# Graph network and expert layer on one core: the roots and the row scaling of the edge layout moved and shared with ScalarE, and the last attention chunk split, with one gathered column in 102 fetched by SyncE

## The chip, the cores and the metric

The kernel runs on one core of one Trainium2 chip. The metric is the device time of one execution in microseconds (us). Three executions of the kernel before gave 6281.04, 6293.95 and 6295.19 us; their median is 6293.95 us. Engines: PE is TensorE, DVE is VectorE, ACT is ScalarE, POOL is GpSimd, SP is SyncE.

## The reference

Node features x (12500 x 256) and 200000 edges (src, dst), sorted by dst, come in. First a graph network: LayerNorm of x, two graph convolutions, and a batch norm whose result is added to x:

```
src, dst = edges and one loop for each node
dinv = rsqrt(number of edges that end at a node)
h = segment_sum((h @ W)[src] * dinv[src] * dinv[dst], dst) + b     # twice: 256 -> 512 -> 256
x = x + gamma * (h - mean) * rsqrt(var + 1e-5) + beta
```

Then a mixture of experts on the LayerNorm of that. Its gate is a graph attention with 4 heads of 4 experts, over 131072 other edges (unsorted) and a loop for each node; its experts are four dense networks:

```
e = leaky_relu(a_src[src] + a_dst[dst]);  ee = exp(e - segment_max(e, dst))
agg = segment_sum(h[src] * ee / segment_sum(ee, dst), dst)         # 16 numbers a node
scores = mean over heads of LayerNorm(agg);  gates = softmax of the best two of four
out = x + sum over experts of gate * (gelu(x @ W1[e] + b1[e]) @ W2[e] + b2[e])
```

## The kernel before

The program is a row of stages; between two of them all engines meet at a barrier. Nodes lie in 98 windows (NW) of 128, one node to a partition; Z holds the 98 x 256 features of each partition in SBUF.

1. `find_degrees` finds the number of edges of each node and takes the row means off Z. ACT sums the squares.
2. `lay_out` (lines 774 to 981) makes what the convolutions read: for each of 1563 tiles of 128 sorted edges the window it adds to, the list of sources `idx`, the node within the window `lo_f`, and the table of scaled features in DRAM that is gathered from. DVE does nearly all of it, in this order: the count chain (windows' edge counts, scans, `row_i`, lines 874 to 914); the roots (lines 915 to 919: degrees and row variances through one ACT square root, `inverse_root`); seven `scale_rows` (line 532), each on a group of 14 windows, 128 x 3584 numbers, after each of which SP stores the group to the table (line 845); four chunks of 416 tiles (lines 922 to 928), where PE's two products for a chunk (lines 969, 970) wait until DVE has read the chunk before them; the feed lists (lines 929 to 944); and a loop over 13 blocks of 128 tiles (lines 947 to 955), where DVE makes two 128 x 128 tiles (`back_f`), PE transposes them (line 979) and DVE copies both results out, one block after another. POOL gathers 13 blocks of dst rows (line 859) as soon as `row_i` is there; DVE waits for all of them ahead of the block loop.
3. `convolve_and_sort`, `between`, `convolve` do the two convolutions. POOL issues 1544 indirect gathers of 128 rows in each; every 64th tile is fetched by SP and ACT instead, one DMA for each row, with the row's number loaded into a register (line 1067).
4. `batch_norm` ends the graph network and writes the tables for what follows.
5. `attend` (lines 1945 to 2321). Attention: 143572 edges (131072 and the loops), sorted by dst, lie as 1122 columns (SC) of 128. They are taken in 11 chunks (CHUNKS) of 102 columns (CW). POOL issues one gather for each column (line 2020) into one of three buffers (DEEP), and reuses a buffer once DVE has weighed the chunk in it. DVE handles a chunk in 11 pieces (`piece`: gaps, running maxima and 20 running sums, by scans along the columns), ACT takes one exponential of it (line 2064) and stores its sums (line 2058). Experts: 49 groups of two windows; PE turns x, multiplies by W1, ACT applies gelu, PE multiplies by W2, and DVE adds the bias (line 2273). SP waits for the fourth bias addition of a group, stores it to `made` (line 2046) and then loads the inputs for two groups on (line 2050). The pieces of the first ten chunks lie between DVE's expert work, from group `begins_at(k)` on; the pieces of the last chunk come behind the last group. Then the sums that cross partitions are carried over in a short chain that begins with `tail`, ends in one scatter, and needs all chunks stored.
6. `combine` reads the sums at each node's end, makes the gates, and mixes x and the four experts' outputs.

Of the kernel before, what the change touches and what calls it, by code (L numbers as in the profile page):

```python
# [22 lines left out]
P = 128  # L23
N = 12500
D = 256
# [747 lines left out]

def lay_out(nc, c, ps, Z, deg, dinv, rstd, table, src_rows, dst_rows, idx, lo_f, win_row, feed, freed, lone_list):
# [10 lines left out]
    with ExitStack() as ctx:  # L785
# [35 lines left out]
        back_f = sb("back_f", [P, 2, 2, P])  # L821
        turned = ps[:, 4:6, 0:2 * P].rearrange("p s (f q) -> p s f q", q=P)
# [8 lines left out]
        lone_t = sb("lone_t", [LONE_ROUNDS, P], I32)  # L831
        s_lone, s_begin, s_kept = (sem(x) for x in ("lone", "begin", "kept"))
        with nc.Block() as block:
            @block.sync
            def _(sp):
# [7 lines left out]
                for g in range(GROUPS):  # L843
                    sp.wait_ge(s_z, g + 1)
                    sp.dma_start(node_rows(table, g * GW, GW), group(Z, g)).then_inc(s_t, 16)
# [18 lines left out]
            def _(dve):  # L864
# [8 lines left out]
                v.memset(got_src[:, whole_blocks, :], 0).then_inc(s_blank, 1)  # L873
                me.did(v.memset(zero_r[:, :], 0.0))
# [40 lines left out]
                me.did(v.tensor_scalar(both[:, 0, :], deg[:, :], 1.0, None, ALU.add))  # L915
                me.link(v.tensor_scalar(both[:, 1, :], rstd[:, :], 1.0 / D, EPS, ALU.mult, ALU.add))
                inverse_root(nc, dve, me, both[:, :, :], root[:, :, :], inv[:, :, :], s_ask, s_root, 1)
                me.did(v.tensor_copy(dinv[:, :], both[:, 0, :]))
                me.link(v.tensor_tensor(rstd[:, :], both[:, 0, :], both[:, 1, :], ALU.mult))
                for g in range(GROUPS):  # L920
                    scale_rows(nc, Z, rstd, s_z, g)
                for q in range(ntb // chunk):
                    at = slice(q * chunk, (q + 1) * chunk)
                    dve.wait_ge(s_rowd, q + 1)
                    me.did(v.tensor_scalar(win_row[:, at], ps[QUADRANT:QUADRANT + 1, 3, 0:chunk], float(NW - 1), None, ALU.min))
                    me.link(v.tensor_tensor(row_of[:, :], ps[0:1, 2, 0:chunk], step_f[0:1, at], ALU.add))
                    dve.sem_inc(s_win)
                    me.link(v.tensor_scalar(row_n[:, at], row_of[:, :], float(rows_of - 1), None, ALU.min))
# [16 lines left out]
                dve.wait_ge(s_src, 32)  # L945
# [12 lines left out]
            def _(pe):  # L958
# [6 lines left out]
                for q in range(ntb // chunk):  # L965
                    at = slice(q * chunk, (q + 1) * chunk)
                    if q:
                        pe.wait_ge(s_win, q)
                    nc.tensor.matmul(ps[:, 3, 0:chunk], c["ones"][0:NW, :], after[0:NW, at], start=True, stop=True)
                    nc.tensor.matmul(ps[0:1, 2, 0:chunk], down[0:NW, 1:2], after[0:NW, at], start=True,  # L970
                                     stop=True).then_inc(s_rowd, 1)
                pe.wait_ge(s_passed, 1)
                nc.tensor.matmul(ps[:, 1, 0:sets], c["ones"][0:NW, :], passed[0:NW, :], start=True, stop=True).then_inc(s_sum, 1)
                for b in range(blocks):
                    pe.wait_ge(s_bf, b + 1)
                    if b >= 2:
                        pe.wait_ge(s_out, b - 1)
                    for f in range(2):
                        m = nc.tensor.transpose(turned[:, b % 2, f, :], back_f[:, b % 2, f, :], c["ident"][:, :])
# [958 lines left out]
CHUNKS = SC // CW  # L1938
# [9 lines left out]
def attend(nc, c, ps, table, idx, same, ends, hist, places, place, xn, W1, b1, W2, b2, made):  # L1948
# [5 lines left out]
    assert CHUNKS * CW == SC and begins_at(CHUNKS - 2) + 2 < groups  # L1954
    with ExitStack() as ctx:
# [50 lines left out]
        s_made = [sem("made0"), sem("made1")]  # L2006
        by_row = places.rearrange("(p n) d -> p n d", n=SC)
        with nc.Block() as block:
            @block.gpsimd
            def _(pool):  # L2010
# [23 lines left out]
            def _(sp):  # L2034
# [4 lines left out]
                with nc.allow_non_contiguous_dma(reason="bias vectors onto partitions"):  # L2039
                    sp.dma_start(b1c[:, :, :], b1.rearrange("e (k p) -> p e k", p=P)).then_inc(s_w, 16)  # L2040
                sp.dma_start(b2r[:, :, :].rearrange("p e d -> p (e d)"),
                             b2.rearrange("(a e) d -> a (e d)", a=1).to_broadcast([P, NE * D])).then_inc(s_w, 16)
                for k in range(groups):
                    s = k % 2
                    sp.wait_ge(s_copied, (k + 1) * NE)
# [9 lines left out]
            def _(act):  # L2055
                def store(k):
                    act.wait_ge(s_row, k + 1)
                    act.dma_start(by_row[:, k * CW:(k + 1) * CW, :], rows[:, k % 2, :, :]).then_inc(s_st[k % 2], 16)

                def exponents(k):  # L2060
# [3 lines left out]
                    nc.scalar.activation(expo[:, k % 2, :, :, :], gaps[:, k % 2, :, :, :], ACT.Exp).then_inc(s_exp, 1)  # L2064
                chunk = 0
                for k in range(groups):
                    for e in range(NE):
# [10 lines left out]
                        if chunk < CHUNKS - 1 and k == begins_at(chunk) + 1 and e == 0:  # L2078
# [3 lines left out]
                exponents(chunk)  # L2082
# [74 lines left out]
            def _(dve):  # L2157
# [3 lines left out]
                def by_head(x):  # L2161
                    return x[:, :, None].to_broadcast([P, CW, HEADS])

                def by_expert(x):
                    return x[:, :, :, None].to_broadcast([P, CW, HEADS, NE])
# [4 lines left out]
                def part(k):  # L2170
                    return slice(k * CW, (k + 1) * CW)

                def take_own(k):

                    dve.wait_ge(s_got[k], 16 * CW)
                    me.link(v.tensor_tensor(own[:, :, :], got[:, k % DEEP, :, CH:ROW], by_head(begins[:, part(k)]), ALU.mult))
                    for h in range(HEADS):
                        before = first_dst[:, CH + h:CH + h + 1] if k == 0 else adst[:, 1 - k % 2, CW - 1, h:h + 1]
                        me.did(v.tensor_tensor_scan(adst[:, k % 2, :, h], same[:, part(k)], own[:, :, h], before,
# [3 lines left out]
                def take_most(k):  # L2183

                    s, o = k % 2, 1 - k % 2
                    me.link(v.tensor_tensor(own[:, :, :], got[:, k % DEEP, :, HG:CH], adst[:, s, :, :], ALU.add))
                    me.link(v.scalar_tensor_tensor(e_of[:, :, :], own[:, :, :], 0.2, own[:, :, :], ALU.mult, ALU.max))
                    if k:
                        me.did(v.tensor_copy(most[:, s, 0, :], most[:, o, CW, :]))
                    for h in range(HEADS):  # L2190
                        before = -BIG if k == 0 else most[:, o, CW, h:h + 1]
                        me.did(v.tensor_tensor_scan(most[:, s, 1:CW + 1, h], fresh[:, part(k)], e_of[:, :, h], before,
# [428 lines left out]
```

## Time and profile before

| | us |
|---|---|
| median of three executions | 6293.95 |
| the profiled execution | 6278.15 |
| its span, first to last instruction | 6276.4 |
| PE busy | 4241.8 (68%) |
| POOL busy | 4285.4 (68%) |
| DVE busy | 3314.8 (53%) |
| ACT busy | 645.2 (10%) |
| lay_out, from 193.6 to 289.2 | 95.6 |
| attend, from 4592.8 to 6044.4 | 1451.6 |

The busy share of an engine is its busy time over the span. PE and POOL both have 68%, but not in the same stages, so these numbers alone don't say what a stage waits for; the rows below are read stage by stage. Times within a stage are counted from the span's start.

### The profile page before, as it was taken

The numbers are of one execution on the slowest core, as the hardware profiler recorded it, in microseconds if no ns is written. First come the engines' busy times: TensorE is split into PE (matmuls) and PEld (weight loads), VectorE is DVE, ScalarE is ACT, GpSimd is POOL, SyncE is SP. The second block draws the span as 40 slices with busy tenths as digits, with TensorE's granted clock in tenths as the row PEclk, the third lists the DMA queues.
The fourth block names the chain that finished last, engine by engine and source line by source line (L and its number), as shares of the span: only waits on it lengthen the run. The fifth ranks groups of instructions, "written<-read, shape, count | busy, mean of one in ns | idle before, by whom it ended". The sixth has DMA issues, their size and how long they took to land. (4 is left out here: it accounts for less than half of the span.)

```text
span 6276.4 us, 89530 instructions
## 1 busy us (share of the span) xinstructions
PE 4241.8 (68%) x16383; PEld 3301.4 (53%) x16384; DVE 3314.8 (53%) x6619; ACT 645.2 (10%) x1572; POOL 4285.4 (68%) x4440
## 2 busy tenths in 40 slices
PE   0255565556655686666666666667789999999926
PEld 0143444444444464444444444445678888888825
DVE  4666665566565565566666666667812222222236
ACT  2000000000000010000000000000532222222214
POOL 6477777777777725777777777774057777777752
PEclk6577778787778788777778788778679999999968
DMA  3333333333333333333333333333532222222259
GB/s 123 112 110 105 106 106 106 106 106 107 106 106 114 106 98 107 108 108 107 108 107 107 107 108 107 107 106 108 164 109 52 68 69 67 68 60 76 60 180 353
DMA packets 372233, 679.83 MB, mean 108 GB/s; under 512 B 99269, under 2 KB 242428, under 8 KB 370409
## 3 DMA queue, kind: packets, MB, share of 16 engines
q0 software_dynamic: 190912, 424.12, 24.9%
q1 hardware_dynamic: 156658, 216.62, 10.2%
q10 hardware_dynamic: 24278, 35.42, 1.6%
q14 instruction: 322, 2.63, 0.1%
q8 instruction: 63, 1.03, 0.1%
HBM read 544.27 MB, written 133.16 MB: 108 GB/s over the span
## 5 line engine op out<-in xcount | busy, mean ns | idle before, releaser
L1020 POOL DMA_INDIRECT v_got<-rows,gnn_idx x1544 | 1459.8, 945 | 608.7 <-issue 470.3
L1020 POOL DMA_INDIRECT u_got<-rows,gnn_idx x1544 | 1490.9, 966 | 470.4 <-issue 470.4
L1541 PE MATMUL ps<-u_got,u_hot 128*128 x3328 | 1151.9, 508 | 799.1 <-issue 366.0
L1254 PE MATMUL ps<-v_got,v_hot 128*128 x3328 | 1139.4, 505 | 673.4 <-DVE Z L1224 336.2
L1541 PEld LDWEIGHTS ps<-u_got,u_hot 128*128 128x128 f32 x3328 | 802.2, 252 | 1143.2 <-issue 1003.3
L2020 POOL DMA_INDIRECT a_got<-rows,ffn_idx x1122 | 1079.5, 962 | 341.9 <-issue 341.9
L1254 PEld LDWEIGHTS ps<-v_got,v_hot 128*128 128x128 f32 x3328 | 800.8, 251 | 942.4 <-issue 803.3
L1350 DVE TENSOR_TENSOR Z<-Z,ps 128x256 f32 x1664 | 698.8, 420 | 784.1 <-PE ps L1541 602.5
L1224 DVE TENSOR_TENSOR Z<-Z,ps 128x256 f32 x1664 | 698.8, 420 | 714.3 <-PE ps L1254 532.7
L2123 PE MATMUL ps<-a_xt,a_w 128*128 128x256 f32 x3136 | 703.3, 380 | 8.7 <-DMA a_b2r<-in_L_ffn_b 8.7
L2134 PE MATMUL ps<-a_w,a_hid 128*128 128x256 f32 x3136 | 700.8, 379 | 0.0
L2273 DVE TENSOR_TENSOR a_y<-ps,a_b2r 128x512 f32<-128x512 f32 x196 | 135.5, 691 | 1070.1 <-PE ps L2134 986.8
L2123 PEld LDWEIGHTS ps<-a_xt,a_w 128*128 128x128 f32 x3136 | 594.9, 191 | 86.9 <-DMA a_b2r<-in_L_ffn_b 9.1
L2134 PEld LDWEIGHTS ps<-a_w,a_hid 128*128 128x128 f32 x3136 | 597.2, 190 | 79.7
L2075 ACT ACTIVATE a_hid<-ps,a_b1c 128x256 f32<-128x256 f32 x784 | 327.4, 470 | 1027.0 <-PE ps L2123 1026.8
L1333 DVE TENSOR_TENSOR u_hot<-ps,gnn_lo 128x512 f32<-128x512 f32 x416 | 284.0, 683 | 3.1 <-ACT ps L1565 1.2
L1194 DVE TENSOR_TENSOR v_hot<-ps,gnn_lo 128x512 f32<-128x512 f32 x416 | 282.8, 680 | 3.4 <-ACT ps L1171 3.4
L1867 ACT ACTIVATE b_sq<-Z 128x512 f32<-128x512 f32 x49 | 30.5, 629 | 2007.0 <-DVE Z L1838 1994.4
L2011 POOL IOTA a_node_i<- 128x98 int32 x1 | 0.2, 210 | 271.9 <-POOLq L122 271.9
L1209 DVE TENSOR_TENSOR v_hot_lo<-ps,dst_lo 128x640 bf16<-128x640 f32 x208 | 169.8, 817 | 0.0
L1585 ACT COPY u_upper<-ps 128x512 f32<-128x512 f32 (+1 forms) x18 | 9.8, 547 | 1496.2 <-PE ps L1551 1448.0
L675 POOL DMA_INDIRECT d_near<-in_dst,d_row_i x98 | 119.3, 1218 | 59.2 <-DVEq L718 29.6
(408 smaller groups left out, 2859.2 us busy)
## 6 DMA issues: line engine op xcount, KB each, us to landing
made<-a_y SPq DMA_DIRECT2D x49, 1024.0 KB, 4.6
g_y<-made SPq DMA_DIRECT2D x49, 1024.0 KB, 14.7
u_got<-rows ACTq DMA_DIRECT2D x1728, 1.0 KB
v_got<-rows ACTq DMA_DIRECT2D x1728, 1.0 KB
u_got<-rows,gnn_idx POOLq DMA_INDIRECT x1544
v_got<-rows,gnn_idx POOLq DMA_INDIRECT x1544
u_got<-rows SPq DMA_DIRECT2D x1344, 1.0 KB
v_got<-rows SPq DMA_DIRECT2D x1344, 1.0 KB
```

The lines of the kernel that those rows point to most:

```text
L1020: nc.gpsimd.indirect_dma_start(out=got[:, g % SLOTS * QT + j, :], out_offset=None, in_=table, in_offset=bass.IndirectOffsetOnAxis(ap=idx[: ...
L1194: nc.vector.tensor_tensor(hot[:, s % 4, :, :], steps[:, None, :].to_broadcast([P, QT, P]), lo_f[:, bass.ds(k * QT, QT), None].to_broadcast ...
L1209: nc.vector.tensor_tensor(hot_lo[:, s // 2 % 2, :, :], steps[:, None, :].to_broadcast([P, CT, P]), dst_lo[:, at, None].to_broadcast([P, CT ...
L1224: nc.vector.tensor_tensor(z, z, part[:, s % 2, j:j + 1, :], ALU.add).then_inc(s_add, 1)
L1254: m = nc.tensor.matmul(part[:, s % 2, j, :], hot[:, s % 4, j, :], got[:, bass.ds(slots[j], 1), :], start=True, stop=True)
L1333: v.tensor_tensor(hot[:, k % 4, :, :], steps[:, None, :].to_broadcast([P, QT, P]), lo_f[:, k * QT:(k + 1) * QT, None].to_broadcast([P, QT, ...
L1350: v.tensor_tensor(z, z, part[:, k % 2, j:j + 1, :], ALU.add).then_inc(s_add, 1)
L1541: m = nc.tensor.matmul(part[:, k % 2, j, :], hot[:, k % 4, j, :], got[:, bass.ds(slots[j], 1), :], start=True, stop=True)
L2020: nc.gpsimd.indirect_dma_start(out=got[:, k % DEEP, j, :], out_offset=None, in_=table, in_offset=bass.IndirectOffsetOnAxis(ap=idx[:, at:at ...
L2075: m = nc.scalar.activation(hid[:, e % 2, f, :, :], up[:, g, a, :, :], ACT.Gelu, bias=b1c[:, e, f:f + 1])
L2123: m = nc.tensor.matmul(up[:, g, a, :, :], w1[:, e, q, f * P:(f + 1) * P], xt[:, s, q, :, :], start=(q == 0), stop=(q == KC - 1))
L2134: m = nc.tensor.matmul(yp[:, e % 2, t, :], hid[:, e % 2, f, t, :], w2[:, e, f, :], start=(f == 0), stop=(f == FC - 1))
```

## The change

In `lay_out`, DVE takes the roots and the scaling of group 0 ahead of the count chain. ACT scales groups 1, 3 and 5, with one activation for each window; DVE keeps 2, 4 and 6, behind the count chain. SP stores the groups in the order 0, 1, 3, 5, 2, 4, 6. PE's products for the 416-tile chunks go to two pairs of banks by turns. In the block loop ACT makes the source half and copies it out, DVE does the node half, and four `back_f` buffers let both run ahead of PE.

In `attend`, the last chunk of 102 columns becomes two, of 60 and 42, both behind the last group. In each of the ten full chunks POOL leaves out the last column; SP fetches its 128 rows with one DMA each, in four parts of 32, one part ahead of SP's wait in each of four expert groups. SP gets the row numbers from ten small DMAs that put a column of `idx` on one partition.

```diff
+TURNS = 4
+BY_ACT = (1, 3, 5)
+BY_DVE = (0, 2, 4, 6)
+STORE_ORDER = (0, 1, 3, 5, 2, 4, 6)
@@ lay_out
-        turned = ps[:, 4:6, 0:2 * P].rearrange("p s (f q) -> p s f q", q=P)
+        turned = ps[:, 4:8, 0:P].rearrange("p (f s) q -> p s f q", f=2)
...
@@ scalar
                 take_root(nc, act, both[:, :, :], root[:, :, :], s_ask, s_root, 1)
+                act.wait_ge(s_scale, 1)
+                for g in BY_ACT:
+                    for w in range(g * GW, (g + 1) * GW):
+                        m = nc.scalar.activation(Z[:, w, :], Z[:, w, :], ACT.Copy, scale=rstd[:, w:w + 1])
+                    m.then_inc(s_z_act, 1)
+                act.wait_ge(s_src, 32)
+                def source(b):
+                    nc.scalar.copy(back_f[:, b % TURNS, 0, :], got_src[:, b, :]).then_inc(s_bf_act, 1)
+                for b in range(TURNS):
+                    source(b)
+                for b in range(blocks):
+                    act.wait_ge(s_tr, b + 1)
+                    nc.scalar.copy(idx[:, b * P:(b + 1) * P], turned[:, b % 2, 0, :]).then_inc(s_out_act, 1)
+                    if b + TURNS < blocks:
+                        source(b + TURNS)
...
@@ vector: both, inverse_root, dinv, rstd now stand here, ahead of the count chain
+                dve.sem_inc(s_scale)
+                scale_rows(nc, Z, rstd, s_z, BY_DVE[0])
                 me.did(v.memset(zero_r[:, :], 0.0))
...
-                for g in range(GROUPS):
+                for g in BY_DVE[1:]:
                     scale_rows(nc, Z, rstd, s_z, g)
...
+                for b in range(TURNS):
+                    node(b)
                 for b in range(blocks):
-                    if b >= 2:
-                        dve.wait_ge(s_tr, b - 1)
-                    v.tensor_copy(back_f[:, b % 2, 0, :], got_src[:, b, :])
-                    v.tensor_scalar(back_f[:, b % 2, 1, :], got_dst[:, b, :], node_c[:, b:b + 1], None,
-                                    ALU.subtract).then_inc(s_bf, 1)
                     dve.wait_ge(s_tr, b + 1)
-                    v.tensor_copy(idx[:, b * P:(b + 1) * P], turned[:, b % 2, 0, :])
                     v.tensor_copy(lo_f[:, b * P:(b + 1) * P], turned[:, b % 2, 1, :]).then_inc(s_out, 1)
+                    if b + TURNS < blocks:
+                        node(b + TURNS)
@@ tensor
-                    if q:
-                        pe.wait_ge(s_win, q)
-                    nc.tensor.matmul(ps[:, 3, 0:chunk], c["ones"][0:NW, :], after[0:NW, at], start=True, stop=True)
+                    if q >= 2:
+                        pe.wait_ge(s_win, q - 1)
+                    nc.tensor.matmul(ps[:, 3 + q % 2 * 4, 0:chunk], c["ones"][0:NW, :], after[0:NW, at], start=True, stop=True)
...
@@ attend
+SHORT = (60, 42)
+WIDTHS = (CW,) * (SC // CW - 1) + SHORT
+CHUNKS = len(WIDTHS)
+LONG = CHUNKS - len(SHORT)
+LONE_GROUPS = 4
...
@@ gpsimd
-                    for j in range(CW):
-                        at = k * CW + j
+                    for j in range(CW - 1 if k < LONG else WIDTHS[k]):
+                        at = sum(WIDTHS[:k]) + j
@@ sync
+                    for k in range(LONG):
+                        at = (k + 1) * CW - 1
+                        sp.dma_start(listed[0:1, k * P:(k + 1) * P].rearrange("a (p b) -> a p b", b=1),
+                                     idx[:, at:at + 1].bitcast(I32)).then_inc(s_listed, 16)
+                sp.wait_ge(s_listed, 16 * LONG)
+                def lone_rows(k, part):
+                    if part == 0 and k >= DEEP:
+                        sp.wait_ge(s_use, k - DEEP + 1)
+                    each = P // LONE_GROUPS
+                    for p0 in range(part * each, (part + 1) * each, TOGETHER):
+                        nodes = nc.values_load_multi_w_load_instructions(
+                            listed[0:1, k * P + p0:k * P + p0 + TOGETHER], ...)[1]
+                        for p, node in enumerate(nodes):
+                            sp.dma_start(got[p0 + p:p0 + p + 1, k % DEEP, CW - 1, :], table[bass.ds(node, 1), :]).then_inc(s_lone[k % DEEP], 16)
+                lone_at = {k * 9 // 2 + part: (k, part) for k in range(LONG) for part in range(LONE_GROUPS)}
                 for k in range(groups):
                     s = k % 2
+                    if k in lone_at:
+                        lone_rows(*lone_at[k])
                     sp.wait_ge(s_copied, (k + 1) * NE)
...
@@ vector
-                    dve.wait_ge(s_got[k], 16 * CW)
+                    w = WIDTHS[k]
+                    dve.wait_ge(s_got[k], 16 * (CW - 1 if k < LONG else w))
+                    if k < LONG:
+                        dve.wait_ge(s_lone[k % DEEP], (k // DEEP + 1) * (16 * P))
...
-                assert chunk == CHUNKS - 1
-                for n in range(11):
-                    piece(chunk, n)
+                assert chunk == LONG
+                for chunk in range(LONG, CHUNKS):
+                    for n in range(11):
+                        piece(chunk, n)
```

The other edits give each operation on a chunk its width `w` in place of CW.

## Rows read from the trace of the kernel before

**Rows 1.** Busy time by engine in two windows: PE, PEld, DVE, ACT, POOL, clock, DMA.

```profile
193.60:289.20 95.60, 25.70 (x54) 8.50 (x54) 72.75 (x127) 1.65 (x2) 33.23 (x15) 0.50 0.47 153
4594.00:5989.40 1395.40, 1378.37 (x6468) 1215.24 (x6468) 314.14 (x628) 363.22 (x816) 1059.86 (x1102) 0.99 0.26 68
```

**Rows 2.** Timeline of the layout, DVE: start, us, engine, line, operation.

```profile
194.34 0.14 DVE L874 MEMSET t_zero_r<- 128x98 f32 x1
...
211.66 0.20 DVE L915 TENSOR_SCALAR t_both<-deg 128x98 f32<-128x98 f32 x1
...
215.79 26.71 DVE L532 TENSOR_TENSOR Z<-Z,rstd 128x3584 f32<-128x3584 f32 x7
...
258.22 1.01 DVE L930 TENSOR_SCALAR tables<-t_step_i 1x1664 int32<-1x1664 int32 x1
...
268.31 0.21 DVE L950 CAST t_back_f<-t_got_src 128x128 f32<-128x128 int32 x1
...
288.90 0.28 DVE L955 COPY gnn_lo<-ps 128x128 f32<-128x128 f32 x1
```

**Rows 3.** Timeline, POOL's gathers of dst rows, first and eighth.

```profile
208.06 1.30 POOL L859 DMA_INDIRECT t_got_dst<-dst_rows,t_row_i  x1 [12.50 <-DVEq L904]
...
217.02 3.49 POOL L859 DMA_INDIRECT t_got_dst<-dst_rows,t_row_i  x1 [0.30 <-issue]
```

**Rows 4.** Line 845, SP's seven stores of the table.

```profile
DMA to landing us min/median/max: 7.0/12.2/15.9
```

**Rows 5.** Timeline: one chunk's wait, one transposition, an ACT copy, ACT scalings.

```profile
247.18 0.58 DVE L925 TENSOR_SCALAR tables<-ps 1x416 int32<-1x416 f32 x1 [2.94 <-PE ps L970]
...
287.97 0.69 PE L979 MATMUL ps<-ident,t_back_f 128*128 128x128 f32 x2 [0.91 <-DVE t_back_f L951]
...
290.05 0.27 ACT L1565 COPY ps<-iota_f 128x128 f32<-128x128 f32 x1 [77.61 <-PEq L122]
...
4459.11 2.07 ACT L1872 ACTIVATE Z<-Z,b_less,b_rstd 128x256 f32<-128x256 f32 x4 [8.95 <-DVEq L1818]
```

**Rows 6.** Timeline of the end of the attention.

```profile
5989.43 0.69 DVE L2273 TENSOR_TENSOR a_y<-ps,a_b2r 128x512 f32<-128x512 f32 x1 [2.76 <-PE ps L2134]
...
6017.31 0.58 DVE L2176 TENSOR_TENSOR a_own<-a_got,a_begins 128x408 f32<-128x408 f32 x1 [27.20 <-DMA a_got<-rows,ffn_idx]
...
6024.80 1.86 DVE L2211 TENSOR_TENSOR a_msg<-a_got,a_expo 128x1632 f32<-128x1632 f32 x1 [0.49 <-ACT a_expo L2064]
...
6034.22 0.33 ACTq L2058 DMA_DIRECT2D places<-a_rows  x1
...
6038.67 0.41 ACT L2088 ACTIVATE a_links<-a_links 20x256 f32<-20x256 f32 x1 [13.91 <-DMA places<-a_rows]
```

**Rows 7.** POOL's gathers of the attention: min/median/max ns, first and last start.

```profile
L2020 POOL DMA_INDIRECT a_got<-rows,ffn_idx x1122: 940/944/2532, 4594.7 to 6015.0; - x187
```

**Rows 8.** Groups of the page: busy us, mean ns, idle before them.

```profile
L1020 POOL DMA_INDIRECT u_got<-rows,gnn_idx x1544 | 1490.9, 966 | 470.4 <-issue 470.4
L2020 POOL DMA_INDIRECT a_got<-rows,ffn_idx x1122 | 1079.5, 962 | 341.9 <-issue 341.9
```

**Rows 9.** Timeline, the gather that stood beside DVE's line 2211.

```profile
5924.57 2.51 POOL L2020 DMA_INDIRECT a_got<-rows,ffn_idx  x1 [0.30 <-issue]
```

**Rows 10.** Timelines of DMA issues by SP and ACT.

```profile
7.31 0.59 ACTq L645 DMA_DIRECT2D d_next<-in_dst  x1
...
298.93 31.23 SPq L1067 DMA_DIRECT2D u_got<-rows  x27
...
3033.42 36.91 ACTq L1067 DMA_DIRECT2D v_got<-rows  x72
...
4595.03 7.91 SPq L2040 DMA_DIRECT2D a_b1c<-in_L_ffn_b  x1
4602.99 5.35 SPq L2041 DMA_DIRECT2D a_b2r<-in_L_ffn_b  x1
...
4643.84 0.47 SPq L2050 DMA_DIRECT2D a_xin<-xn  x1
```

More of the change, by code:

```diff
@@ L842, in _ @@
                 sp.dma_start(lone_list, lone_t[:, :]).then_inc(s_kept, 16)
-                for g in range(GROUPS):
-                    sp.wait_ge(s_z, g + 1)
+                for g in STORE_ORDER:
+                    if g in BY_ACT:
+                        sp.wait_ge(s_z_act, BY_ACT.index(g) + 1)
+                    else:
+                        sp.wait_ge(s_z, BY_DVE.index(g) + 1)
                     sp.dma_start(node_rows(table, g * GW, GW), group(Z, g)).then_inc(s_t, 16)
@@ L1953, in attend @@
     groups = NW // XT
-    assert CHUNKS * CW == SC and begins_at(CHUNKS - 2) + 2 < groups
+    assert sum(WIDTHS) == SC and begins_at(LONG - 1) + 2 < groups
     with ExitStack() as ctx:
@@ L2006, in attend, with part @@
         s_made = [sem("made0"), sem("made1")]
+        listed = sb("listed", [1, LONG * P], I32)
+        s_listed, s_pass = sem("listed"), sem("pass")
+        s_lone = [sem(f"lone{k}") for k in range(DEEP)]
         by_row = places.rearrange("(p n) d -> p n d", n=SC)
+        def part(k):
+            return slice(sum(WIDTHS[:k]), sum(WIDTHS[:k + 1]))
         with nc.Block() as block:
@@ L2057, in store @@
                     act.wait_ge(s_row, k + 1)
-                    act.dma_start(by_row[:, k * CW:(k + 1) * CW, :], rows[:, k % 2, :, :]).then_inc(s_st[k % 2], 16)
+                    act.dma_start(by_row[:, part(k), :], rows[:, k % 2, 0:WIDTHS[k], :]).then_inc(s_st[k % 2], 16)
                 def exponents(k):
@@ L2077, in _ @@
                             m.then_inc(s_hid, 1)
-                        if chunk < CHUNKS - 1 and k == begins_at(chunk) + 1 and e == 0:
+                        if chunk < LONG and k == begins_at(chunk) + 1 and e == 0:
                             exponents(chunk)
                             chunk += 1
-                assert chunk == CHUNKS - 1
-                exponents(chunk)
+                assert chunk == LONG
+                for chunk in range(LONG, CHUNKS):
+                    exponents(chunk)
                 store(chunk)
@@ L2218, in sum_up @@
                     for r in range(lo, hi):
                         h = (r if r < HEADS else (r - HEADS) // NE)
-                        new = expo[:, s, 1, :, h] if r < HEADS else msg[:, :, r - HEADS]
-                        before = 0.0 if k == 0 else rows[:, o, CW - 1, r:r + 1]
-                        me.did(v.tensor_tensor_scan(rows[:, s, :, r], expo[:, s, 0, :, h], new, before, ALU.mult, ALU.add))
+                        new = expo[:, s, 1, 0:w, h] if r < HEADS else msg[:, 0:w, r - HEADS]
@@ L2223, in sum_up @@
+                        before = 0.0 if k == 0 else rows[:, o, WIDTHS[k - 1] - 1, r:r + 1]
+                        me.did(v.tensor_tensor_scan(rows[:, s, 0:w, r], expo[:, s, 0, 0:w, h], new, before, ALU.mult, ALU.add))
                     me.settle()
@@ L2276, in _ @@
                             take_turned(k + 1)
-                        if chunk < CHUNKS - 1 and k >= begins_at(chunk):
+                        if chunk < LONG and k >= begins_at(chunk):
                             n = (k - begins_at(chunk)) * NE + e
@@ L2281, in _ @@
                                 chunk += 1
-                assert chunk == CHUNKS - 1
-                for n in range(11):
-                    piece(chunk, n)
+                assert chunk == LONG
+                for chunk in range(LONG, CHUNKS):
+                    for n in range(11):
+                        piece(chunk, n)
                 s = chunk % 2
@@ L2292, in widen @@
                                              four[:, :, None].to_broadcast([P, HEADS, n])))
-                widen(tail[:, 0, :], most[:, s, CW, :])
-                me.did(v.tensor_copy(tail[:, 1, :], rows[:, s, CW - 1, 0:CH]))
+                widen(tail[:, 0, :], most[:, s, WIDTHS[chunk], :])
+                me.did(v.tensor_copy(tail[:, 1, :], rows[:, s, WIDTHS[chunk] - 1, 0:CH]))
                 me.link(v.tensor_scalar(tail[:, 2, :], whole[:, 0:1].to_broadcast([P, CH]), -1.0, BIG, ALU.add, ALU.mult))
```

84 lines of the change are left out of this document (46 added, 38 removed).

## The prediction

> **What bounds the kernel now.** I read the busy time in windows first, then the timeline of the two stages that are edited, then the rows of single operations. In the layout [rows 1] DVE is busy 73 of 95.6 us, everyone else far less. The reader is to see in [rows 2] that DVE's rows run nearly without a gap from 194.3 to 289.2: the count chain to 211.7, the roots to 215.8, seven scalings to 242.5, four chunks to 258.2, the feed lists to 268.3, thirteen blocks to 289.2. What DVE no longer does there comes off the stage. In the attention PE is busy 1378 of 1395 us until the last group [rows 1], so it looks like the bound; but its last result is added at 5989.4, and DVE then sits 27.2 us for a gather [rows 6]. POOL issues without a stop from 4594.7 to 6015.9 [rows 7], 1.27 us a gather (0.962 busy and 0.305 of issue, [rows 8]). So POOL ends this stage, and behind it stands all of the last chunk's work on DVE, 6017.31 to 6034.22 = 16.9 us. The two convolutions are untouched, so they should only move.
>
> **Layout, part by part.** All times are those of the trace, the sums are differences.
> *Scalings.* Seven take 26.71 us [rows 2], 3.82 each. Three go to ACT: DVE saves 11.4. ACT's nearest row scales 128x256 four times in 2.07 us, 0.52 each [rows 5], so 14 windows cost 7.2 and three groups 21.7. ACT can begin when the roots are done, near 199, and ends near 221, while DVE still has its own groups until 231: hidden. Without that cover the excess over 231 would count.
> *Roots.* Moved, not removed: 4.1 us (211.66 to 215.79). The square root may have to wait for ACT's start-up; I take 4.3, cost 0.2, between 0 and 1.5.
> *The gathers of dst rows.* The move pushes `row_i` back by the roots and one scaling, 8.1 us: the first gather goes from 208.1 to 216.2 [rows 3]. Three fit in before the other scalings, three at 3.8 us (3.49 and 0.30 of issue, the pitch beside a scaling, [rows 3]) during them, seven at 1.25 after 231: the last ends near 240; the last gather of the attention took 1.4 from its end to DVE's start (6014.97 + 0.94 to 6017.31, [rows 6, 7]), so data near 242. DVE asks for them at 251: hidden by 9 us.
> *Stores.* The last is issued at 231 instead of 242.5; the slowest of the seven took 15.9 to land [rows 4], so 247 against an end near 260: hidden.
> *Chunks.* Before, 242.5 to 258.2 = 15.7 us, 4.65 each: the scalings end at 242.5 and DVE comes to the second chunk at 247.18, after 2.94 idle for PE [rows 5]. DVE's own part is thus 1.71, of which some 1.3 stands ahead of the hand-over to PE (two instructions of 0.58), which leaves 3.3 for PE. With two pairs of banks the first two products wait ready at 231.2; the third is ready 1.3 + 3.3 later, the fourth 3.3 after that, and DVE needs 1.7 more: 9.6. Saved 6.0 (between 4 and 9).
> *Blocks.* Before 20.9 us (268.31 to 289.18), 1.6 a block. Now ACT has two copies a block (0.27 each, [rows 5]) and DVE two (0.28 and a little less). PE's pair takes 0.69 [rows 5], and with two result buffers the round from a transposition to the one that reuses its buffer, about 0.69 + 0.29 + 0.1 = 1.1, serves two blocks: 0.55. I take 0.65 a block and 1.0 to start, 9.5 us; the ends are 6.8 (0.45 a block) and 15.3 (no overlap, 1.1 a block). Saved 11.4 (5.6 to 14.1).
> *Sum:* 11.4 - 0.2 + 6.0 + 11.4 = 28.6 us, the stage then ending near 260.6 instead of 289.2.
>
> **Attention, part by part.**
> *POOL* issues ten gathers fewer. Beside no DVE work of a chunk one costs 0.944 + 0.305 = 1.25 [rows 7, 8]: 12.5 us off its end.
> *DVE's chunk of 60* now runs from 5990.1, when the last expert result is added, while POOL issues its last ten gathers; before, DVE was idle there. [Rows 9] show a gather stretched to 2.51 us beside a DVE product of 1.85. Over the stage that is 962 - 944 = 18 ns on 1122 gathers, 20 us, or 2.0 per chunk, nearly all in the ten that overlap. For 60 of 102 columns: +1.2 us.
> The Trainium skill bears on this ("SBUF — State Buffer", section "SBUF: two separate sides"): VectorE and GpSimd share a port pair as an exclusive lock held for a whole instruction, which a VectorE operation with two SBUF inputs can take too. Taken literally for every operation of this chunk, the delay would be much more than the trace's 2 us a chunk; that is the fourth rival. The trace agrees for the large operations ([rows 3, 9]) only.
> *The wait* then ends at 6017.3 - 12.5 + 1.2 = 6006.0.
> *Is DVE free by then?* A two-input operation takes 0.58 us for 408 numbers and 1.86 for 1632 [rows 6]: 1.05 ns a number and 0.15 fixed. The 16.9 us of a full chunk are some 37 instructions in a row, so about 5.5 fixed and 11.4 that go with the columns. 60 columns: 5.5 + 6.7 = 12.2, DVE done at 6002.3, before 6006.0: hidden, with 3.7 to spare. 42 columns: 5.5 + 4.7 = 10.2 (7.0 if nothing were fixed, 16.9 if all were). The last store is issued at 6016.2 instead of 6034.2: 18.0 saved.
> *The last store* has 42 columns instead of 102; before, it was waited for 6038.67 - 6034.22 = 4.4 us. I take 0.8 less, 0 to 2.
> *SP.* ACT issues 72 such row fetches, register loads included, in 36.9 us: 0.51 each [rows 10]. A part of 32 is 16.4 us, in an expert group of 28 us (1378/49, [rows 1]). It begins right behind SP's input load (4643.84 for the first group, [rows 10]) and so ends some 10 us before SP is wanted again: hidden. Behind SP's wait stand the store to `made` and the input load for two groups on; PE reads that load half a group later, so 9 more us of delay (14 less the landing) would still cost nothing. A chunk's four parts end before DVE takes the chunk: part 3 of chunk k is fetched in group 4.5k + 3, `begins_at(k)` is 4.5k + 4.5 or more.
> *The ten index loads*, 128 numbers of 4 bytes each: the nearest rows are 0.59 us (124 such numbers) and 7.91 (2048 of them, behind large loads) [rows 10]. I take 0.6, the row with the same count: 6 us, plus the first part 16.4. SP is through with the load of that row at 4602.9 and has one more large load to issue, so from about 4608: done near 4631, before 4643. The upper end is the third rival's condition.
> *Sum:* 18.0 + 0.8 = 18.8 us. `combine` should only start earlier.
>
> **Total.** 28.6 + 18.8 = 47.4 us. The profiled execution took 6278.15 (span 6276.4), so its like would take 6230.8, span 6229. It lies 15.8 under the median of the three runs; those four executions average 6287.1, which I take as the likelier base for a new median: 6239.7, say 6240.
>
> **The rivals.**
> *1. The layout waits for its gathers.* If DVE holds each of the 13 up by 3.8 us, their data are there at 216.2 + 49.4 + 1.4 = 267 instead of 242, and the blocks begin 16 us late: 6256. For: seven rows had this pitch [rows 3]. Against: only three scalings are left behind them. Chance 0.09.
> *2. SP's fetches slow POOL's.* The gathers of the first convolution, beside the same kind of fetches, have a mean of 966 ns against 944 [rows 7, 8]. 22 ns on 1112 gathers is 24 us: 6264. Against: that stage has much other DVE work. Chance 0.07.
> *3. The index loads hold SP.* At 7.91 us each, SP is free at 4608 + 79 + 16 = 4704 instead of 4644, less the slack PE is some 50 us late; it would end at 6039, and 22.4 us of both short chunks follow: 6062 against 6034. 28 lost, 28.6 won in the layout: 6287, no change. Chance 0.05.
> *4. The chunk of 60 holds the last gathers* in full, ten of its 12 us: the wait ends near 6015: 6249. Chance 0.05.
> *5. Slower: SP cannot keep up.* If a fetch costs what [rows 10] give for SP in the first convolution, 31.23/27 = 1.16 us (waits included), a part with store and load takes 37.9 us against 28. Forty groups then go at SP's pace; PE gets its inputs of group 45 near 4615 + 1520 + 5 = 6140, has some 4.5 groups left, 6265, and ends with 22 us of chunks at 6288: 254 late, net 225: 6512. It decides from (28.0 - 0.9)/32 = 0.85 us a fetch. Against: 0.51 without waits. Chance 0.04.
>
> **How the numbers follow.** The forecast, that both stages give what the sum says, has 0.70. Its own range: the terms' bounds (6 on the blocks, 3 on the chunks and 3 to 6 on the tail, not all at once) and the spread of the runs before (6281 to 6295), so 6226 to 6254. The range for 8 in 10 goes on to rivals 1, 2 and 4: 6224 to 6264. What a measurement can tell is 0.3%, 19 us: faster means below 6275. Forecast and rivals 1, 2 and 4 lie there, 0.91; rival 3 is within, 0.05; rival 5 slower, 0.04.
>
> **What would show it.** In the changed profile: the next stage's first row near 261; ACT's scalings over before 231; no DVE idle time ahead of the first block; block pitch near 0.65. In the attention, which begins 28.6 earlier: DVE's last wait near 4 us instead of 27, the store behind it 18 us sooner after the stage's start; the group pitch of PE still 28.0; SP's row fetches at 0.51; POOL's mean still near 0.96; `combine` as long as before. The forecast is wrong if PE waits for an input load, if DVE waits for SP's rows, if POOL's mean rises by over 10 ns, or if the convolutions change their length by more than a few us.

## The result, and the profile after

The changed kernel took 6245.32 us (median of 6 runs, 6239.09 to 6248.71), the kernel before, beside it, 6294.76 (6 runs, 6281.04 to 6297.45): ratio 0.9923, 95% interval [0.991, 0.9935]. That is 49.4 us less; 47.4 were predicted, and 6240 for the median.

The profiled execution took 6242.93 us, span 6241.2. I cut both spans at three rows that SP issues in every version: its first load of the layout, the first list load of the convolution behind it, and the first weight load of the attention; a fourth is `combine`'s first vector load. The last column is the same kernel profiled a second time, on another chip (the tenth experiment).

| stretch, us | before | after | after, second profile |
|---|---|---|---|
| layout | 193.91 to 290.03 = 96.1 | 194.49 to 262.81 = 68.3 | 192.75 to 261.19 = 68.4 |
| two convolutions and what lies between | 4302.8 | 4309.1 | 4302.4 |
| attention | 4592.78 to 6055.28 = 1462.5 | 4571.89 to 6020.00 = 1448.1 | 4563.55 to 6008.06 = 1444.5 |
| combine | 221.1 | 221.2 | 222.2 |
| span | 6276.4 | 6241.2 | 6230.3 |

In the layout, the timeline of the changed kernel (start, us, engine, line, operation, in brackets the idle time before it and what ended it) answers to [rows 2, 3, 5]. DVE first:

```profile
194.86 1.22 DVE L900 TENSOR_SCALAR t_both<-deg 128x98 f32<-128x98 f32 x1
194.92 1.21 DVE L901 TENSOR_SCALAR t_both<-rstd 128x98 f32<-128x98 f32 x1
...
220.80 11.49 DVE L532 TENSOR_TENSOR Z<-Z,rstd 128x3584 f32<-128x3584 f32 x3
232.32 0.58 DVE L953 TENSOR_SCALAR tables<-ps 1x416 int32<-1x416 f32 x1
...
236.98 0.58 DVE L953 TENSOR_SCALAR tables<-ps 1x416 int32<-1x416 f32 x1 [1.18 <-PE ps L999]
...
253.24 0.87 DVE L976 TENSOR_SCALAR t_back_f<-t_got_dst,t_node_c 128x128 f32<-128x128 int32 x4 [1.21 <-DMA t_got_dst<-dst_rows,t_row_i]
```

ACT's share and PE's blocks:

```profile
199.99 16.86 ACT L865 ACTIVATE Z<-Z,rstd 128x256 f32<-128x256 f32 x42 [3.41 <-DVEq L905]
253.67 7.94 PE L1011 MATMUL ps<-ident,t_back_f 128*128 128x128 f32 x26 [12.04 <-DVE t_back_f L976]
```

And POOL's gathers of dst rows, the second to the fourth and the last:

```profile
218.80 1.75 POOL L885 DMA_INDIRECT t_got_dst<-dst_rows,t_row_i  x1 [0.30 <-issue]
220.85 12.26 POOL L885 DMA_INDIRECT t_got_dst<-dst_rows,t_row_i  x1 [0.30 <-issue]
233.41 0.95 POOL L885 DMA_INDIRECT t_got_dst<-dst_rows,t_row_i  x1 [0.30 <-issue]
...
246.00 1.96 POOL L885 DMA_INDIRECT t_got_dst<-dst_rows,t_row_i  x1 [0.30 <-issue]
```

The reader is to see three things: the pitch of the blocks fell from 1.6 us to 0.61; one gather lasted 12.26 us, from 0.05 us behind the start of DVE's three scalings (11.49 us together) to 0.82 us behind their end; and DVE had to wait for the gathered rows after all, 1.21 us. Before, beside seven scalings from 215.79 to 242.50, POOL's rows were these: a gather that began 0.02 us ahead of the first scaling took its usual 0.94, and each of the seven behind it got through near the end of one scaling:

```profile
215.77 0.94 POOL L859 DMA_INDIRECT t_got_dst<-dst_rows,t_row_i  x1 [0.31 <-issue]
217.02 3.49 POOL L859 DMA_INDIRECT t_got_dst<-dst_rows,t_row_i  x1 [0.30 <-issue]
220.81 3.50 POOL L859 DMA_INDIRECT t_got_dst<-dst_rows,t_row_i  x1 [0.30 <-issue]
224.62 3.50 POOL L859 DMA_INDIRECT t_got_dst<-dst_rows,t_row_i  x1 [0.30 <-issue]
```

In the attention the rows that answer to [rows 6] are these. DVE goes from the last expert result straight into the chunk of 60, and waits 8.25 us for the chunk of 42, where it waited 27.20 for the chunk of 102:

```profile
5969.04 0.69 DVE L2339 TENSOR_TENSOR a_y<-ps,a_b2r 128x512 f32<-128x512 f32 x1 [2.76 <-PE ps L2199]
5969.65 0.40 DVE L2241 TENSOR_TENSOR a_own<-a_got,a_begins 128x240 f32<-128x240 f32 x1
...
5977.55 4.39 DVE L2288 TENSOR_TENSOR_SCAN a_rows<-a_expo,a_rows,a_msg 128x60 f32<-128x60 f32 x16
5990.19 0.33 DVE L2241 TENSOR_TENSOR a_own<-a_got,a_begins 128x168 f32<-128x168 f32 x1 [8.25 <-DMA a_got<-rows,ffn_idx]
```

SP's queue in the first expert group of the stage: ten index loads, a part of 32 rows, then the store and the input load of the group. The gap of 10.6 us between the end of the rows and the store is SP's slack:

```profile
4588.09 6.38 SPq L2087 DMA_DIRECT2D a_listed<-ffn_idx  x10
4596.89 15.51 SPq L2103 DMA_DIRECT2D a_got<-rows  x32
4623.05 0.40 SPq L2110 DMA_DIRECT2D made<-a_y  x1
4623.50 0.46 SPq L2114 DMA_DIRECT2D a_xin<-xn  x1
```

### The profile page after: what moved, and what is told of

Same layout as the page of the kernel before. It is cut to its first block and busy times, and to the rows that moved or that the text cites. A ratio compares the mean times of both kernels' runs of the same rounds, so it can differ in the third digit from the quotient of the medians.

```text
span 6241.2 us, 93642 instructions
## 1 busy us (share of the span) xinstructions
PE 4225.0 (68%) x16383; PEld 3278.1 (53%) x16384; DVE 3307.5 (53%) x6627; ACT 668.8 (11%) x1641; POOL 4286.2 (69%) x4430
## 5 line engine op out<-in xcount | busy, mean ns | idle before, releaser
L1286 PE MATMUL ps<-v_got,v_hot 128*128 x3328 | 1123.0, 498 | 703.0 <-SPq L1119 360.2
L1286 PEld LDWEIGHTS ps<-v_got,v_hot 128*128 128x128 f32 x3328 | 785.5, 247 | 970.0 <-issue 834.4
```

What stands on the lines that cost most here:

```text
L1286: m = nc.tensor.matmul(part[:, s % 2, j, :], hot[:, s % 4, j, :], got[:, bass.ds(slots[j], 1), :], start=True, stop=True)
```

## The experiments

Four on one chip, three rounds; the kernel before took 6282.16 there (6275.17 to 6288.56).

**Layout alone.** The diff's hunks in `lay_out`, the attention as before.

```diff
+BY_ACT = (1, 3, 5)
+BY_DVE = (0, 2, 4, 6)
...
 CW = 102
 CHUNKS = SC // CW
```

> The layout's part of the change alone; the attention as before. My theory: the two parts lie in stages that never overlap, so this part alone takes the layout from 96 to 69 us and nothing else moves: 27 to 28 us below the kernel before. In the profile the layout's gathers of dst rows stand still through DVE's three scalings in a row and land about 1 us after DVE wants them. Rival: the layout change also costs in the stages behind it (in the changed kernel the two convolutions and the batch norm together were 6 us longer, and POOL's mean gather 3 ns longer); then this kernel shows that too: the convolutions' gathers at 949 ns median again, and only some 21 us below before.

Measured: 6253.17, ratio 0.9954 [0.9937, 0.997], 29.0 less. The layout took 68.5 us, the gather of 12.26 us and a wait of 1.35 were there again. The rival's sign was there too: the convolutions' gathers had a median of 949 ns, and the stretch of the convolutions took 4310.4 us, 7.7 more than before. But the time was not 21 us below before, and this profiled execution (6264.26) is the slowest of the kernel's four. Kernels with the same layout had 946 or 947 in three other profiles below, and the split alone, with the layout as before, had 949. The rival is refuted; the 949 does not come from the layout.

**Attention alone.** The other half, layout as before.

```diff
-CHUNKS = SC // CW
+SHORT = (60, 42)
+WIDTHS = (CW,) * (SC // CW - 1) + SHORT
```

> The attention's part of the change alone; the layout as before. My theory: 18 to 19 us below the kernel before when both executions have the same gather time (ten gathers 12.5, the shorter tail 6.5, the shorter last store 1.6, less 1 to 2 for gathers stretched beside DVE's chunk of 60). Rival: SP's 1280 row fetches lengthen POOL's gathers by 3 ns each (947 against 944 in the changed kernel): then this kernel's attention gathers have a higher median than its own convolution gathers by more than the kernel before has, and the gain is 14 to 15.

Measured: 6262.19, ratio 0.9973 [0.9962, 0.9983], 20.0 less. The stage took 1445.5 us, 17.0 less than before, and DVE waited 3.78 us for the chunk of 42. The halves add up: 29.0 + 20.0 = 49.0, against 49.4 for both at once on the first chip. Neither is seen to hide or feed the other.

**The split alone**: the attention alone, with all columns gathered by POOL again.

```diff
-                    for j in range(CW - 1 if k < LONG else WIDTHS[k]):
+                    for j in range(WIDTHS[k]):
```

> Attention: only the last chunk is split into 60 and 42; POOL gathers all 1122 columns, SP fetches none. My theory: POOL still ends at the same place, DVE's tail behind the last gather falls from 16.9 to 10.5, the last store lands 1.6 sooner, and the chunk of 60, which now stands some 12 us ahead of the last gather, costs POOL 1 us: 6 to 8 us below before. Rival (the split is only worth something with the shorter gather chain): under 2 us.

Measured: 6273.06, ratio 0.9985 [0.9975, 0.9994], 9.1 less; 6 to 8 were expected. DVE still waited 20.70 us, for the chunk of 42. The profiled execution was the slowest of the ten (6283.85), with gathers of 947 ns in the attention; its stage took 1459.6 us. The unchanged attention of the layout alone, also with 947, took 1469.2: 9.6 less for the split, like against like.

**SP's column alone**: the attention alone, with the last chunk whole.

```diff
-SHORT = (60, 42)
+SHORT = (CW,)
```

> Attention: SP fetches the last column of the first ten chunks, the last chunk stays whole (102 columns). My theory: POOL ends ten gathers, 12.5 us, sooner and the tail of 16.9 stays: 12 to 13 us below before, and with the split alone it adds up to the whole attention part. Rival (SP's fetches slow POOL's gathers by 3 ns each): 9 us.

Measured: 6270.01, ratio 0.9982 [0.9973, 0.9992], 12.1 less; DVE waited 13.42 us for the whole chunk. 9.1 + 12.1 = 21.2, against 20.0 together. Gathers had a median of 944 ns here and in the attention alone, both with SP's fetches, and 947 with the split alone, which has none. Their means were 963 and 965 ns, against 962 before and 967 with the split alone. SP's fetches are not seen to slow POOL.

Four more, three rounds; before took 6282.6 (6275.17 to 6297.42).

**The shares of the layout**: the changed kernel with chunk loop and block loop taken back.

```diff
-                    nc.tensor.matmul(ps[:, 3 + q % 2 * 4, 0:chunk], ...
+                    nc.tensor.matmul(ps[:, 3, 0:chunk], ...
...
-                nc.scalar.copy(idx[:, b * P:(b + 1) * P], turned[:, b % 2, 0, :]).then_inc(s_out_act, 1)
...
+                    v.tensor_copy(idx[:, b * P:(b + 1) * P], turned[:, b % 2, 0, :])
```

> The changed kernel with two parts of the layout taken back: the chunk loop on one pair of banks again, and the block loop as before (DVE alone, two buffers). Roots first, ScalarE's three groups and the whole attention stay. My theory gives the layout three separate terms: chunks 6.0 us, blocks 11.4 us, scalings the rest (27.8 measured for all, so 10.4). Then this kernel's chunk stretch on DVE is 15.6 us long again and the blocks take 20.1, the layout is 68.6 + 6.0 + 11.4 = 86 us, and the time about 6282 - 20 - 10.4 = 6251. Rival: the terms hide one another (the dst rows' gathers, held behind the scalings, set the start of the blocks in any case): then the chunks are worth nothing, the gathers land where they did, and the layout is 80 us and the time 6245.

Measured: 6248.52, ratio 0.9946 [0.993, 0.9963], 34.1 less. The layout took 192.21 to 277.59 = 85.4 us, so roots and scalings bring 10.7, chunks and blocks 17.1 together. The timeline of that kernel has the old pitch of 4.65 and 1.60 us:

```profile
230.05 0.58 DVE L942 TENSOR_SCALAR tables<-ps 1x416 int32<-1x416 f32 x1
...
234.70 0.58 DVE L942 TENSOR_SCALAR tables<-ps 1x416 int32<-1x416 f32 x1 [2.94 <-PE ps L987]
...
257.02 0.29 DVE L971 CAST gnn_idx<-ps 128x128 uint32<-128x128 f32 x1 [0.78 <-PE ps L996]
...
258.62 0.29 DVE L971 CAST gnn_idx<-ps 128x128 uint32<-128x128 f32 x1 [0.78 <-PE ps L996]
```

The rival (terms that hide one another: 80 us) is refuted.

**ScalarE scales five groups.**

```diff
-BY_ACT = (1, 3, 5)
-BY_DVE = (0, 2, 4, 6)
+BY_ACT = (1, 3, 5, 4, 6)
+BY_DVE = (0, 2)
```

> The changed kernel with ScalarE scaling five of the seven groups (1, 3, 5, 4, 6) and DVE two (0 and 2), one of them behind the count chain. ScalarE: 70 x 0.40 = 28 us from 200 to 228, DVE loses 2 x 3.83 = 7.7 us ahead of the chunks. Theory: the first gather of dst rows was held 12.26 us only because three scalings stood back to back, so it takes about 4.6 us now, the last gather is issued near 238.5 and its rows land 7 us later at 245.5 to 248; DVE asks at 252.0 - 7.7 = 244.4. The layout ends 5 to 7.7 us sooner: 61 to 64 us, and the time is about 6282 - 49 - 6 = 6227 where the changed kernel on this chip would be 6233. Rival: the first gather is long for a reason of its own (first use of the indices, the queue): then it still takes 12 us, the rows land at 253 and the gain is 0.

Measured: 6228.29, ratio 0.9913 [0.9897, 0.993], 54.3 less. The held gather shrank to 4.66 us, as expected, and DVE started the blocks at 245.79 instead of 253.24:

```profile
220.82 4.66 POOL L885 DMA_INDIRECT t_got_dst<-dst_rows,t_row_i  x1 [0.30 <-issue]
...
245.79 0.88 DVE L976 TENSOR_SCALAR t_back_f<-t_got_dst,t_node_c 128x128 f32<-128x128 int32 x4 [1.34 <-DMA t_got_dst<-dst_rows,t_row_i]
```

But the layout took 65.3 us, 3.0 less and not 5 to 7.7. I had named no price for what came next. SP's waits in this kernel (us in total, times, longest), between 193 and 263, show it:

```profile
SPq L849 <- DVE t_lone_t L939: 21.2, 1, 21.2
SPq L840 <- DMA rows<-Z: 10.8, 1, 10.8
...
SPq L840 <- PEq L840: 0.2, 1, 0.2
```

SP ended its stage waiting for the landing of the table's stores, with PE done (0.2; in the changed kernel this row reads 3.9). These seven stores keep the DMA engines full for some 40 us. This is the engines' busy share in tenths, in 40 slices from 195 to 263 (1.7 us each):

```profile
DMA  5910000000000199999999999999999999998001
```

The first of the stores stands in SP's queue behind the small list's store, which waits 21.2 us for the count chain, though group 0 is scaled at 203.9.

**SP fetches two columns** in the last seven wide chunks.

```diff
+COLS = tuple(2 if k >= 3 else 1 for k in range(LONG)) + (0,) * len(SHORT)
...
-                    for j in range(CW - 1 if k < LONG else WIDTHS[k]):
+                    for j in range(WIDTHS[k] - COLS[k]):
```

> The changed kernel, with SP fetching two columns instead of one in the last seven of the ten wide chunks (7 x 128 rows more). Theory: POOL's gathers still end the stage (DVE waited 8.25 us for the chunk of 42); seven gathers fewer are 7 x 1.27 = 8.9 us, so the wait goes to nearly nothing and the time falls by 8 us, to about 6225 on this chip; 64 rows take SP 31 us for each part, over a group's 29, but the 4 parts have 4.5 groups. Rival 1: SP comes late with the made stores and the loads of x, the expert layer's loop waits for it, and the stage is longer by up to 10 us. Rival 2: SP's extra transfers slow POOL's gathers: their median over 944 to 947 ns and the gain gone.

Measured: 6423.3, ratio 1.0229 [1.0212, 1.0246], 140.7 us slower than before, and so 190 slower than the changed kernel. It is the first rival of the expectation, which had put it at up to 10 us. SP's queue, in a group with 32 rows and in the first two with 64:

```profile
4922.97 15.50 SPq L2106 DMA_DIRECT2D a_got<-rows  x32
4947.36 0.40 SPq L2113 DMA_DIRECT2D made<-a_y  x1
4947.81 0.47 SPq L2117 DMA_DIRECT2D a_xin<-xn  x1
4950.81 32.65 SPq L2106 DMA_DIRECT2D a_got<-rows  x64
4983.51 0.40 SPq L2113 DMA_DIRECT2D made<-a_y  x1
4983.96 0.46 SPq L2117 DMA_DIRECT2D a_xin<-xn  x1
4986.92 33.80 SPq L2106 DMA_DIRECT2D a_got<-rows  x64
```

And two rows of that kernel's waits in the stage (us, times, longest):

```profile
PE ps L2173 <- DMA a_xin<-xn: 139.6, 24, 7.4
POOL a_heads_in L2067 <- ACTq L2154: 166.7, 1, 166.7
```

With 32 rows the store waits for DVE; with 64 it follows at once, 0.05 us behind: SP is the bound, and a group takes 36.2 us instead of 28.05. The half group without rows in each chunk gives back only some 8 us every second chunk: there the store comes 18.9 us behind the one before it (5093.01 to 5111.94), because SP then waits for DVE's additions again. That these in turn wait for PE, which does no group in under 28.05, fits and is not shown. A chunk of five groups costs 24.3 us more (4950.81 to 5115.36 = 164.6, less 5 x 28.05), one of four 4 x 8.15 = 32.6; four and three of them make 195. Measured: this attention is 194 us longer than that of the shares' kernel (1638.2 against 1444.2). The prediction's own bound for rival 5, a group's time by the rows in it, would be (28.0 - 0.9) / 64 = 0.42 us a fetch here, under the 0.51 of the trace. I didn't apply it. Rival 2 is refuted: the median of the gathers was 944 ns.

**Both of these.**

```diff
+BY_ACT = (1, 3, 5, 4, 6)
...
+                    for j in range(WIDTHS[k] - COLS[k]):
```

> Both of the other two together: ScalarE scales five groups, SP fetches two columns in the last seven wide chunks. Theory: 49 us below before for the changed kernel, 6 more in the layout, 8 more in the attention: about 6282 - 63 = 6219, ratio 0.990. Rival: one of the two gives nothing (then 6225 to 6233).

Measured: 6424.91, ratio 1.0229 [1.0212, 1.0246], as the last and not 6219. The layout took 65.7 us, as with five groups alone (65.3).

Two on another chip, five rounds; before took 6284.17 (6280.59 to 6286.96).

**Stores first, and 84 and 18.**

```diff
-                sp.wait_ge(s_begin, 1)
-                sp.dma_start(lone_list, lone_t[:, :]).then_inc(s_kept, 16)
                 for g in STORE_ORDER:
+                    if g == STORE_ORDER[3]:
+                        sp.wait_ge(s_begin, 1)
+                        sp.dma_start(lone_list, lone_t[:, :]).then_inc(s_kept, 16)
...
-SHORT = (60, 42)
+SHORT = (84, 18)
```

> ScalarE's five groups, and two edits more: SP issues the table's stores of groups 0, 1 and 3 before the small list's store (which waits for the count chain, 217.2 us) instead of after it; and the attention's last chunk is split 84 and 18 instead of 60 and 42. Theory for the layout: with five groups on ScalarE it ended at 259.81 because the seven stores, issued from 217.58 on, filled the DMA engines until about 258.8; issued from 204 they end near 246, the blocks end the layout at about 254.9, 4.9 us sooner. Theory for the attention: DVE's wait of 8.25 us for the chunk of 42 becomes about 5 (84 columns take 15.3 by 5.2 + 0.12 a column), the last chunk takes 7.4 instead of 10.5: 3.0 us. On this chip then 6228.3 - 8 = 6220 for a median, ratio to before 0.990. Rival for the layout: the last blocks' or table's landing is bound by something else, and it stays at 259.8; for the attention: the chunk of 84 waits for its own gathers and the gain is 0 (then 6228).

Measured: 6222.66 (6221.14 to 6223.87), ratio 0.9902 [0.9887, 0.9917]: 61.5 less than before, and 11.3 less than the changed kernel on the same chip, whose runs begin at 6226.74. The layout took 192.27 to 252.47 = 60.2 us, 5.1 less than with five groups alone (4.9 expected). SP's waits between 193 and 263 in this kernel:

```profile
SPq L840 <- DMA rows<-Z: 10.9, 1, 10.9
SPq L840 <- PEq L840: 9.0, 1, 9.0
```

The stores now end 9.0 us before PE, and the blocks end the layout. The attention did not follow: 1446.0 us against 1444.5 in the changed kernel beside it. DVE's row for the chunk of 18, and the store:

```profile
5970.37 0.23 DVE L2242 TENSOR_TENSOR a_own<-a_got,a_begins 128x72 f32<-128x72 f32 x1 [4.19 <-DMA a_got<-rows,ffn_idx]
...
5978.76 0.33 ACTq L2123 DMA_DIRECT2D places<-a_rows  x1
```

The wait was 4.19 us (about 5 expected), but in the changed kernel beside it, with gathers of 945 ns as here, it was 4.51 already and not 8.25. From its end to the store it took 8.39 us instead of 10.46 (7.4 expected). The last gather was done at 5966.94 and its rows came 3.4 us later, against 1.5 in the changed kernel. The store of the 84 columns had been issued at 5966.27, during that gather; that it is what delays the rows fits, and is not shown. From the last expert result to `combine` this leaves 46.2 us against 46.6. The other 1.9 us arose before that, in code that the edit leaves alone.

**The changed kernel again.** No edit.

> The changed kernel once more, beside the other on the same chip. Its profile before showed gathers of 949 ns (convolutions) and 947 (attention), the kernel before 946 and 944. If that is a state of one execution it may come out as either here, and with 946 the attention starts 4571.9 - 6 = 4566 and the span is about 6231; if it belongs to this program it is 949 again and the span 6241. Median: 6233 to 6238 on this chip, ratio 0.992.

Measured: 6233.94 (6226.74 to 6236.35), ratio 0.9918 [0.9905, 0.9932]. Its gathers, in the second convolution, the first and the attention (min/median/max ns):

```profile
L1052 POOL DMA_INDIRECT v_got<-rows,gnn_idx x1544: 941/947/959, 2360.3 to 4290.4; - x193
L1052 POOL DMA_INDIRECT u_got<-rows,gnn_idx x1544: 942/947/2242, 262.4 to 2223.9; - x193
L2061 POOL DMA_INDIRECT a_got<-rows,ffn_idx x1112: 940/945/2527, 4565.5 to 5975.8; - x186
```

In the first profile of the same kernel, on the first chip, it was 949, 949 and 947. On the chip of the first eight experiments the convolutions' gathers had 946 in five profiles and 949 in three, though no edit touches them; five groups alone had 949, and with SP's two columns beside them 946. So the gather's length goes with the execution and not with the edits. One program with both values on one chip is not on record.

## Why the prediction was right, point by point

- **The layout**: 28.6 predicted, 27.7 to 27.8 measured in the four profiles with the change's layout in full.
  - *Scalings and roots* 11.2, measured 10.7. ACT was quicker than its nearest row (0.40 us a window for 0.52); the roots took 5.1 us instead of 4.3, since DVE's first two operations lasted 1.2 us each instead of 0.20; they stood beside an iota on POOL.
  - *Chunks* 6.0: 232.32 to 241.88 = 9.6, as predicted.
  - *Blocks* 11.4: a pitch of 0.61 for 0.65, 8.7 us for 9.5.
  - *Gathers hidden by 9 us*: this step failed, in two terms. The three scalings did not pass three gathers, they held one for 12.26 us, so that the last gather ended at 247.96 instead of near 240. And its rows came 5.3 us behind its end, where I counted 1.4 from the last gather of the attention. DVE had them at 253.2 instead of 242 and waited 1.2 us. It is the first rival in small; that it cost no more is owed to the 9 us of slack. In this stage the DMA engines carry the table's stores while the rows are fetched; with the stores issued first and done sooner, the rows came 4.5 us behind the last gather (238.33 to 242.79). That the stores delay them fits, and is not shown.
  - *Stores hidden*: right, with 3.9 us to spare instead of 13; they were issued one behind another from 217.6 and landed late, which I had read from one row's maximum and not from what the DMA engines carry in sum.
- **The attention**: 18.8 predicted, 18.0 measured in the second profile, 17.0 alone, 14.4 in the first profile. The 14.4 compares unlike executions: the unchanged attention of the layout alone took 1469.2 us with gathers of 947 ns, 6.7 more than before with 944, and against it the first profile's is 21.1 shorter.
  - *The chunks of 60 and 42*: 12.4 and 10.5 for 12.2 and 10.2.
  - *DVE's wait*: 3.7 predicted; 3.78, 4.27 and 4.51 in the profiles where a gather's median was 944 or 945, 8.25 and 8.21 where it was 947. 3 ns on 1112 gathers are 3.3 us, most of the difference.
  - *Chunk of 60 beside the last gathers*: the changed kernel's gathers there last 0.94 to 1.11, none is held for a whole chunk, so the fourth rival is refuted.
  - *Last store*: 0.8 predicted; from it to ACT's next operation it took 4.45 us before and 3.05 after, 1.4 less. DVE's chain, and no longer the store's landing, ended that wait.
  - *SP*: rows 0.49 us each for 0.51, index loads 0.64 for 0.6, through at 4612 with the store asked for at 4623, so the third rival and the fifth did not occur.
  - *Rival 2* did not occur either: in the five profiles with SP's one column and a median of 944 or 945 ns, the mean of the attention's gathers was 963 to 967 ns, against 962 before, where the rival counted on 22 ns more. Its ground, 966 ns in the first convolution, had a counterexample in the profile before, where the second convolution has the same fetches:

```profile
L1020 POOL DMA_INDIRECT v_got<-rows,gnn_idx x1544 | 1459.8, 945 | 608.7 <-issue 470.3
```

- **The convolutions** were to only move. They took 6.3 us more in the first profile and 0.4 less in the second. By kernel: 4298.1 to 4307.1 us in the eight profiles whose gathers had a median of 946 or 947, 4309.0 to 4313.9 in the four with 949; both kinds occur with and without SP's fetches. This is the spread between executions, and neither a cost nor a gain of the change. On the chip of the first eight experiments the three profiled executions with 949 ns were also the slowest of their kernels, by 8 to 10.5 us (6264.26, 6283.85, 6241.59).
- **The base.** For a like execution I predicted a span of 6229: 6230.3 in the second profile (gathers 947 and 945, against 946 and 944 before). The median was 5.3 above 6240: the median before, with more runs, was 6294.76 and not 6287.1, 7.7 higher, and the gain was 2.0 larger than the sum. That the time itself came so close is in part luck, since the two offset each other; the gain, 49.4 here and 50.2 in the tenth experiment against 47.4, is not.
- **The lock.** The Trainium skill ("SBUF — State Buffer", section "SBUF: two separate sides") has the port pair locked for a whole instruction. I trusted it for the large operations and rejected it for the small ones. The traces agree: a gather lasted 3.49 us beside a scaling of 3.82, and 2.14 beside DVE's product of 1.56 in the chunk of 84, but 0.94 to 1.17 in the chunk of 60. That chunk's largest operation, of 1.16 us, began 0.05 us behind a gather in both profiles of the changed kernel, and that gather lasted 0.94; so did, before, the one that began 0.02 us ahead of the first scaling (215.77). What decided the layout is whether a waiting gather gets in between two operations. It did at the end of each of the seven scalings before (3.49 or 3.50 us each), and not once in three after.

## What to carry to other kernels

Price each engine's queue by its total within the unit that paces the others, here 28.05 us an expert group, and apply that test to every edit: 16 us of row fetches cost nothing, 33 cost 8.15 a group. When compute leaves a stage, ask how long the stage's transfers take in sum and what stands ahead of the first of them in its queue: moving three stores past one waiting store was worth 5.1 us, once DVE was short enough. A difference of a few us between two kernels needs a second profile of the same one.

## What was unexpected of the hardware

- A gather that starts 0.05 us after the first of three scalings in a row (220.80, 220.85) lasts 12.26 us, in all five profiles with that layout's scalings; where only one scaling stands there it lasts 4.65 or 4.66, in three profiles. One that starts 1.2 us into a scaling, before, gets through at its end, though the next scaling follows at once. Why is open.
- Two small DVE operations last 1.22 and 1.21 us beside POOL's iota, 0.20 where they stood before [rows 2].
- The median of some 1544 gathers is 946, 947 or 949 ns by execution; over 3088 of them 3 ns are 9.3 us, about half of what this kernel's measurement can tell.
